# Inverse norms by a power on GpSimd, first loads in a new order, and a stack of transfers shared by two queues

## The chip, the cores and the metric

The kernel runs on one Trainium2 chip, on all 8 cores, each with 4 of the 32 sequences. There is no exchange between cores. The metric is the device time of the slowest core in microseconds. Before the change it is 410.24 us, the median of 3 runs (409.46 to 412.83).

## The reference, cut to what matters

The reference is a model of two blocks on x (32 x 256 x 128). Block 0 is adaptive-norm attention with 16 heads of 8 (rotary, windowed), then a layer of 8 small experts. Block 1 is a gated linear recurrence with a small feed-forward and then a local transformer of 2 layers with 8 heads of 64. In the local attention queries and keys are divided by their norms:

```
l2norm(t) = t / clip(norm(t, axis=-1), 1e-12)
q = l2norm(to_heads(h @ wqkv, q)) * q_scale;  k = l2norm(...) * k_scale
q, k = rotary_xpos(q, k)
o = softmax(mask(8 * q k^T)) v;   x = x + o @ wo
x = x + (a * gelu(g)) @ w2 + b2,  (a, g) = layernorm(shift(x)) @ w1 + b1
```

## The kernel before

Each core holds four batches b of 256 tokens, two tiles of 128. The work has three parts, each written as a set of stages for each engine: `block0_attention` (names a_), `middle` (experts and recurrence, f_) and `block1_local` (l_). A stage is a small function called for one batch, or in local attention for one unit i of 8 (two layers of four batches), c = 0 to 3 being the query and key halves of the two token tiles. Every engine has a table of stages with a place for each call, and `in_turn` (L66) issues all its calls in the order of places. So each engine's order is fixed by hand-written numbers, and a stage that waits holds up all behind it on its engine. The stages wait on semaphores only.

At the start SP issues the loads: cT, the first part of the modulation weights (wmod), the identity, vec, the rotation factors (rope, with an access pattern whose outermost dimension is 4), their bias columns (turned), all six attention weights (w) in one, the tokens of batch 0 (x), the mask, tokens of batches 1 to 3, and the rest of wmod. `load_late` (L268) issues the ten loads of the middle part. DVE begins with memsets (L582 to L584), then takes statistics (`measure`, L602) and normalises (L615); POOL takes the inverse root with a power (L735). TensorE transposes (xT), makes the query product (`proj_q`, L356), DVE rotates (L632), TensorE makes the key product (`proj_k`, L365), DVE rotates, POOL adds (`add_terms`, L706) and takes the low half (`low_half`, L712), ScalarE the high half (L782). SP then copies these halves into stacked operands by 15 transfers for a batch (`stack`, L271): 3 to k_dense and 12 to q_apart, which POOL has cleared (L741). Scores (L379) wait for all of them. For each quad of heads a row of negated maxima follows (`row`, L286). TensorE fills its idle places with products of zeros (`stay_warm`, L337).

In local attention ScalarE squares each product (L2283), DVE rotates it and sums the squares by head into l_ss (L2057 to L2066), ScalarE takes the root (L2288), DVE clips and takes the reciprocal l_rn (L2071, L2075). POOL multiplies the keys by it (`unit_keys`, L2210), DVE the negated maxima (L2095), and ScalarE's exponential takes it as scale (L2306). POOL also splits the inputs (L2191, L2194), adds the rotated terms (L2201) and divides the probabilities by their sum (L2217). [...]

## Time and profile before

| what | before |
|---|---|
| median of 3 runs | 410.24 us |
| profiled execution, its own time | 409.23 us |
| its span, slowest core (7) | 407.5 us |
| spans of the 8 cores | 398.8 to 407.5 us |
| mean granted clock of TensorE, core 7 | 0.933 |
| PE, DVE, ACT, POOL busy | 340.1, 273.4, 262.0, 190.2 us |

Busy times are of one core; share of busy time is an average over stages with different limits. The time is that of the slowest core and holds a little more than its span. The granted clock is the share of full speed at which TensorE was allowed to run.

### The profile page before, as it was taken

To read this page: it belongs to the slowest core of one execution; us is meant where nothing else is said; L and a number is where in the kernel's file an instruction comes from. 1 tells how busy PE (TensorE), PEld (TensorE's weight loads), DVE (VectorE), ACT (ScalarE), POOL (GpSimd) and SP (SyncE) were. 2 spreads that over 40 slices of the span, in tenths; PEclk is the share of its full clock that TensorE was granted. 3 is DMA by queue.
4 is the path that set the end of the run, shared out by engine and by line. 5 is a ranking of instruction groups with operands and counts; after the bars stand their busy time and mean duration, and the time that the engine had idled before them with its cause. 6 is when DMAs were issued, how large, how long until landed. Compare 5 with 4: busy or idle time off the path is not lost.

```text
span 407.5 us, 8456 instructions; the slowest of 8 cores (398.8 to 407.5 us)
## 1 busy us (share of the span) xinstructions
PE 340.1 (83%) x2968; PEld 252.8 (62%) x2968; DVE 273.4 (67%) x680; ACT 262.0 (64%) x632; POOL 190.2 (47%) x222
## 2 busy tenths in 40 slices
PE   4187788999999979978668689899989777999995
PEld 1154556666777657655455467678967555777884
DVE  3326655565866554577989999653698998855265
ACT  1130154365668675568879898989443799988832
POOL 3133145173435434244764866642455685635420
PEclk9565999999999995799989999999988999899999
DMA  5712020101000810001005003110012120011001
GB/s 109 173 44 74 6 71 29 62 2 68 13 2 7 264 29 0 1 2 39 13 15 168 14 2 101 41 41 2 14 39 80 45 60 2 2 40 40 2 2 51
DMA packets 16565, 18.03 MB, mean 44 GB/s; under 512 B 3730, under 2 KB 13196, under 8 KB 16524
## 3 DMA queue, kind: packets, MB, share of 16 engines
q1 hardware_dynamic: 16524, 17.49, 15.0%
q8 instruction: 24, 0.39, 0.4%
q14 instruction: 17, 0.14, 0.1%
HBM read 7.46 MB, written 0.52 MB: 20 GB/s over the span
## 4 chain that ended last, share of the span: by engine, by line
PE 43%; DVE 22%; issue 12%; POOL 8%; ACT 8%; DMA 4%; SPq 1%; DVEq 0%; POOLq 0%; ACTq 0%
DVE l_mx L2091 3%; PE bank L1942 3%; DMA x_tok<-in_x 3%; PE bank L1891 3%; DVE l_ss L2066 2%; DVE l_ra L2057 2%; PE bank L1835 2%; ACT l_probs L2306 2%; PE bank L439 2%; PE bank L1876 2%; PE bank L460 2%; DVE l_qkT L2083 2%; POOL l_qk L2201 2%; DVE l_rb L2061 2%; PE bank L175 2%
## 5 line engine op out<-in xcount | busy, mean ns | idle before, releaser
L2306 ACT ACTIVATE l_probs<-bank,l_negm,l_rn 128x128 f32<-128x128 f32 x128 | 56.7, 462 | 1.6 <-DVE l_negm L2095 1.4
L2217 POOL TENSOR_TENSOR l_probs<-l_probs,l_rec 128x512 f32<-128x512 f32 x32 | 33.5, 1056 | 34.5 <-DVE l_rec L2103 34.5
L728 POOL TENSOR_SCALAR_AFFINE_SELECT a_probs<-a_probs 128x512 f32<-128x512 f32 x48 | 29.9, 643 | 40.1 <-ACT a_probs L804 39.8
L2201 POOL TENSOR_TENSOR l_qk<-l_ra,l_rb 128x512 f32<-128x512 f32 x32 | 40.8, 1279 | 13.9 <-DVE l_rb L2061 13.8
L645 DVE TENSOR_REDUCE a_negm<-bank 128x2 fp32r<-128x512 f32 (+1 forms) x48 | 32.0, 687 | 15.4 <-PE bank L395 9.3
L1751 PE MATMUL bank<-l_wsplit,l_hsplit 128*128 128x512 f32 x96 | 31.2, 442 | 2.9 <-DVE l_rb L2061 2.6
L804 ACT ACTIVATE a_probs<-bank 128x512 f32<-128x512 f32 x48 | 26.8, 594 | 9.8 <-PE bank L439 9.5
L1805 PE MATMUL bank<-ident,l_qk 128*128 128x128 f32 x128 | 20.0, 278 | 15.7 <-DVE l_qkT L2083 14.6
L2091 DVE TENSOR_REDUCE l_mx<-bank 128x4 f32<-128x512 f32 x32 | 21.8, 681 | 13.9 <-PE bank L1835 13.8
L1805 PEld LDWEIGHTS bank<-ident,l_qk 128*128 128x128 f32 x128 | 14.2, 141 | 21.0 <-issue 9.5
L2306 ACT ACTIVATION_READ_ACCUMULATOR l_probs<-bank,l_negm,l_rn 128x1 f32 x128 | 26.7, 209 | 0.0
L114 PE MATMUL bank<-still 128*128 128x512 bf16 x70 | 25.4, 443 | 1.3 <-DVE still L671 1.3
L2283 ACT ACTIVATE l_sq<-bank 128x512 f32<-128x512 f32 x32 | 18.9, 600 | 10.8 <-PE bank L1751 10.5
L2320 ACT ACTIVATE l_pT<-bank 128x512 f32<-128x512 f32 x32 | 19.2, 600 | 8.0 <-PE bank L1852 6.9
L2083 DVE COPY l_qkT<-bank 128x512 f32<-128x512 f32 x32 | 21.8, 681 | 1.9 <-PE bank L1805 1.7
L1942 PE MATMUL bank<-l_xsplit,l_w1split 128*128 128x256 f32 (+1 forms) x144 | 21.8, 294 | 1.2 <-DVE l_hm L2132 1.2
L2210 POOL TENSOR_TENSOR l_qk<-l_qk,l_rn 128x512 f32<-128x512 f32 x16 | 16.7, 1046 | 12.7 <-DVE l_rn L2075 12.4
L1751 PEld LDWEIGHTS bank<-l_wsplit,l_hsplit 128*128 128x128 f32 x96 | 17.1, 198 | 8.2 <-DVE l_rb L2061 3.2
L2057 DVE TENSOR_TENSOR l_ra<-bank,l_cos 128x512 f32<-128x512 f32 x32 | 21.6, 676 | 0.6 <-ACT l_sq L2283 0.5
L2061 DVE TENSOR_TENSOR l_rb<-bank,l_sin 128x512 f32<-128x512 f32 x32 | 21.7, 678 | 0.0
L2066 DVE TENSOR_REDUCE l_ss<-l_sq 128x8 f32<-128x512 f32 x32 | 21.5, 673 | 0.0
L1852 PE MATMUL bank<-ident,l_probs 128*128 128x128 f32 x128 | 20.2, 280 | 1.4 <-ACT l_pT L2320 1.2
(271 smaller groups left out, 953.9 us busy)
## 6 DMA issues: line engine op xcount, KB each, us to landing
l_hv<-l_hsplit SPq DMA_DIRECT2D x8, 256.0 KB, 2.4
l_ve<-l_v SPq DMA_DIRECT2D x8, 256.0 KB, 3.2
a_k_dense<-a_qk_halves SPq DMA_DIRECT2D x12, 128.0 KB
a_q_apart<-a_qk_halves SPq DMA_DIRECT2D x48, 32.0 KB
l_wqkv<-in_wqkv SPq DMA_DIRECT2D x2, 768.0 KB, 5.4
l_hs<-l_h SPq DMA_DIRECT2D x8, 128.0 KB, 2.0
l_ve<-l_v SPq DMA_DIRECT2D x8, 128.0 KB, 3.1
l_w<-in_w SPq DMA_DIRECT2D x2, 341.0 KB, 5.0
```

The source lines that it names most:

```text
L645: nc.vector.tensor_reduce(negm[:, p, h:h + n, 0 if k == 0 else 1], sbank[at % 2][:, :].rearrange("p (h k) -> p h k", h=n), axis=AX_X, op=A ...
L728: nc.gpsimd.affine_select(heads, heads, [[0, QUAD], [later, P]], ALU.is_ge, 0.0, base=0, channel_multiplier=-later).then_inc(s_keep, 1)
L1751: last = nc.tensor.matmul(bank[:, :], x[:, p, hh, t * P:(t + 1) * P], wsplit[:, wh, m, :], start=n == 0, stop=n == SPLIT - 1)
L1805: last = nc.tensor.transpose(trbank[:, k * P:(k + 1) * P], qk[:, p, c, 2 * k:2 * k + 2, :].rearrange("p h d -> p (h d)"), g.ident[:, :])
L1942: last = nc.tensor.matmul(upbank[turn(p, k)][which][0:size[k], 0:S], w1split[:, wh, hidden(k, which)], xsplit[:, p, xh, :], start=n == 0, ...
L2057: nc.vector.tensor_tensor(ra[:, c % 2, :, :], src, cos[:, i // B, t, m, :].unsqueeze(1).to_broadcast([P, H1, DH1]), ALU.mult).then_inc(s_r ...
L2061: nc.vector.tensor_tensor(halves(rb[:, c % 2, :, :]), halves(src)[:, :, ::-1, :], sin[:, i // B, t, m, :].rearrange("p (i d) -> p i d", i= ...
L2083: nc.vector.tensor_copy(qkT[:, p, m, :, t * P:(t + 1) * P], trbank[:, :].rearrange("p (k s) -> p k s", k=PAIRS)).then_inc(s_trc, 1)
L2091: nc.vector.tensor_reduce(mx[:, p, c, :], sbank[c % 2][:, :].rearrange("p (k s) -> p k s", k=PAIRS), axis=AX_X, op=ALU.max, negate=True).t ...
L2201: nc.gpsimd.tensor_tensor(qk[:, p, c, :, :], ra[:, c % 2, :, :], rb[:, c % 2, :, :], ALU.add).then_inc(s_sum, 1)
L2217: nc.gpsimd.tensor_tensor(probs[:, c, :, :], probs[:, c, :, :], rec[:, p, c, :].unsqueeze(2).to_broadcast([P, PAIRS, P]), ALU.mult).then_i ...
L2306: last = nc.scalar.activation(probs[:, c, k, :], sbank[c % 2][:, k * P:(k + 1) * P], ACT.Exp, bias=negm[:, p, c, k:k + 1], scale=rn[:, p, ...
```

## The change

The first loads are in another order: x of batch 0, the query weights, cT, identity, first wmod, key weights, query rope, turned, key rope, x of batch 1, x of batch 2, value and output weights, mask, x of batch 3, vec, the rest of wmod. The weights are three loads in place of one, and rope eight in place of one, each of 32 partitions and one side. The regrouping of weights on ScalarE is in two parts. Of the 15 stacking transfers of batch 0, six are issued by ScalarE. `load_late` follows the stack of batch 0. In local attention `root` (ScalarE) and `inverse` (DVE) go; DVE clips the sum of squares at 1e-24 and POOL takes it to the power -0.5. All tables of places are new; those of the start and of the inverse norms are shown.

```diff
-                 (w[:, :, :].rearrange("p m e -> p (m e)"), I["w0"], in_w), (g.vec[:, :], I["vec"], in_vec),
-                 (rope[:, :, :].rearrange("p m s -> p (m s)"), I["rope0"].rearrange("(r n) m s -> n r (m s)", n=QUAD), in_rope),
+                 (w[:, 4:6, :].rearrange("p m e -> p (m e)"), I["w0"][:, 4 * D:6 * D], in_w), (g.vec[:, :], I["vec"], in_vec),
+                 (w[:, 0:2, :].rearrange("p m e -> p (m e)"), I["w0"][:, 0:2 * D], in_wq),
...
+                 (w[:, 2:4, :].rearrange("p m e -> p (m e)"), I["w0"][:, 2 * D:4 * D], in_wk)]
...
+        def load_rope(of_k, arrived):
+            def stage(_, p):
+                by_group = I["rope0"].rearrange("(r n) m s -> n r m s", n=QUAD)
+                for n in range(QUAD):
+                    sp.dma_start(rope[n * GROUP:(n + 1) * GROUP, 2 * of_k:2 * of_k + 2, :],
+                                 by_group[n, :, 2 * of_k:2 * of_k + 2, :]).then_inc(arrived, 16)
...
                 for n in range(QUAD):
-                    at = part * GROUP + n * DH0
-                    sp.dma_start(apart[at:at + DH0, p, :, n, :].bitcast(F32), ...
+                    if b or n < QUAD - SHARE:
+                        query_rows(sp, p, part, of_q, n, s_stack)
...
-            (load(0), 0, (0,)),
-            (load(1), 0, (1,)),
-            (load(2), 0, (7,)),
...
+            (load(0), 0, (2,)),
+            (load(1), 0, (4,)),
+            (load(2), 0, (0,)),
+            (load(3), 0, (3,)),
+            (load(4), 0, (11,)),
+            (load(5), 0, (14,)),
+            (load(6), 0, (1,)),
+            (load(7), 0, (7,)),
...
-            (stack, 0, (15, 18, 22, 28,)),
-            (row(0), 0, (16, 21, 26, 31,)),
-            (load_late, 0, (14,)),
+            (stack, 0, (17, 21, 25, 31,)),
+            (row(0), 0, (19, 24, 29, 34,)),
+            (load_late, 0, (18,)),
+            (load(14), 0, (5,)),
+            (load_rope(0, in_rope), 0, (6,)),
+            (load_rope(1, in_rope_k), 0, (8,)),
...
-            (xT, 0, (15, 25, 38, 104,)),
-            (proj_q, 0, (18, 26, 39, 108,)),
-            (proj_v, 0, (23, 36, 76, 138,)),
-            (scores(0), 0, (41, 78, 115, 171,)),
+            (xT, 0, (15, 33, 61, 113,)),
+            (proj_q, 0, (17, 39, 65, 117,)),
+            (proj_v, 0, (21, 54, 99, 148,)),
+            (scores(0), 0, (46, 83, 122, 179,)),
...
-            (clear, 0, (0, 5,)),
-            (inverse_root, 0, (1, 2, 6, 16,)),
+            (clear, 0, (1, 5,)),
+            (inverse_root, 0, (0, 4, 6, 15,)),
...
+        def stack_too(b, p):
+            after(act, s_hi, b)
+            after(act, s_lo, b)
+            after(act, s_zero, p)
+            for part, (of_q, _) in enumerate(OF):
+                for n in range(QUAD - SHARE, QUAD):
+                    query_rows(act, p, part, of_q, n, s_stack_too)
...
+            (regroup, 0, (1, 2,)),
+            (modulate, 0, (3, 6, 12, 38,)),
+            (copy_v, 0, (5, 11, 36, 57,)),
+            (stack_too, 0, (7,)),
+            (high_half, 0, (4, 8, 23, 49,)),
...
-        def inverse(i, p):
-            since(dve, s_root, i)
-            nc.vector.tensor_scalar(ss[:, p, :, :], ss[:, p, :, :], 1e-12, None, ALU.max).then_inc(s_clip, 1)
-            since(dve, s_clip, i)
-            since(dve, s_exp, i - 2, CH)
-            since(dve, s_kn, i - 2, T)
-            nc.vector.reciprocal(rn[:, p, :, :], ss[:, p, :, :]).then_inc(s_rn, 1)
+        def clip(i, p):
+            since(dve, s_ss, i, CH)
+            nc.vector.tensor_scalar(ss[:, p, :, :], ss[:, p, :, :], 1e-24, None, ALU.max).then_inc(s_clip, 1)
...
-            (inverse, 0, (191, 211, 225, 247, 295, 305, 327, 342,)),
+            (clip, 0, (189, 207, 227, 243, 292, 307, 327, 344,)),
...
+            (copy_qk(0), 0, (192, 211, 230, 245, 296, 313, 331, 342,)),
+            (copy_qk(1), 0, (194, 213, 231, 249, 298, 315, 333, 349,)),
+            (maxima(2), 0, (209, 228, 244, 260, 311, 329, 347, 361,)),
+            (maxima(3), 0, (210, 229, 246, 263, 312, 330, 348, 363,)),
...
+        def inverse_norms(i, p):
+            if i == 0:
+                since(pool, const_set, 0)
+            since(pool, s_clip, i)
+            since(pool, s_negm, i - 2, CH)
+            since(pool, s_exp, i - 2, CH)
+            nc.gpsimd.tensor_tensor(rn[:, p, :, :].rearrange("p c h -> p (c h)"), ss[:, p, :, :].rearrange("p c h -> p (c h)"),
+                                    power[:, 0:1].to_broadcast([P, CH * H1]), ALU.pow).then_inc(s_rn, 1)
...
+            (add_terms(3), 0, (109, 118, 134, 145, 167, 175, 187, 201,)),
+            (inverse_norms, 0, (110, 119, 131, 142, 168, 176, 191, 198,)),
+            (unit_keys(0), 0, (111, 120, 132, 143, 169, 177, 192, 199,)),
+            (unit_keys(1), 0, (112, 121, 135, 147, 170, 179, 193, 202,)),
...
-        def root(i, p):
-            since(act, s_ss, i, CH)
-            nc.scalar.activation(ss[:, p, :, :], ss[:, p, :, :], ACT.Sqrt).then_inc(s_root, 1)
```

## Rows read from the trace of the kernel before

**Rows 1.** Spans of the cores: core, span, mean granted clock.

```profile
core 7: 407.5 us, clock 0.933
```

**Rows 2.** SP's queue in order of time: start us, us, what it issues.

```profile
0.81 0.44 SPq L265 DMA_DIRECT2D a_cT<-in_cT  x1
4.64 0.58 SPq L265 DMA_DIRECT2D x_tok<-in_x  x1
17.74 0.42 SPq L914 DMA_DIRECT2D m_w<-in_w_rec  x1
29.66 0.69 SPq L279 DMA_DIRECT2D a_k_dense<-a_qk_halves  x1
37.48 3.12 SPq L283 DMA_DIRECT2D a_q_apart<-a_qk_halves  x4
```

**Rows 3.** DVE in order of time; in brackets the idle time before, and its releaser.

```profile
5.17 0.11 DVE L584 MEMSET a_v_aug<- 128x64 f32 x1
15.35 0.49 DVE L608 BATCH_NORM_STATS2 a_raw<-x_tok 128x6 f32<-128x128 f32 x2 [10.06 <-DMA x_tok<-in_x]
```

**Rows 4.** Stretches: length, busy times, granted clock, DMA share, GB/s.

```profile
12.00:14.00 2.00, 0.00 (x0) 0.00 (x0) 0.00 (x0) 0.00 (x0) 0.00 (x0) 0.50 0.40 101
```

**Rows 5.** DMA issues by tensor: KB each, us from issue to landing.

```profile
a_w<-in_w SPq DMA_DIRECT2D x1, 384.0 KB, 10.6
a_cT<-in_cT SPq DMA_DIRECT2D x1, 4.0 KB, 2.0
```

**Rows 6.** All engines in order of time, 0 to 52 us.

```profile
20.13 2.07 PE L361 MATMUL bank<-a_hT,a_wqk 128*128 128x256 f32 x4 [0.56 <-ACT a_hT L778]
...
25.29 0.88 DVE L632 SCALAR_TENSOR_TENSOR a_rot<-bank,a_turned,a_rope 128x256 f32<-128x256 f32 x2 [2.17 <-PE bank L368]
...
28.31 1.27 POOL L717 TENSOR_TENSOR a_qk_halves<-a_rot,a_qk_halves 128x512 fp32r<-128x512 f32 x1 [0.80 <-ACT a_qk_halves L785]
...
29.52 3.51 POOL L741 MEMSET a_q_apart<- 97x4096 f32 x1
...
42.92 1.13 PE L361 MATMUL bank<-a_hT,a_wqk 128*128 128x256 f32 x4 [0.66 <-ACT a_hT L778]
...
44.14 0.75 PE L395 MATMUL bank<-a_k_dense,a_q_apart 96*128 96x128 f32 x4
...
49.12 1.53 SPq L289 DMA_DIRECT2D a_q_apart<-a_negT  x2
```

**Rows 7.** Stretches: PE, PEld, DVE, ACT, POOL busy, clock, DMA share, GB/s.

```profile
220.00:240.00 20.00, 15.76 (x222) 11.36 (x222) 19.12 (x43) 18.59 (x52) 14.23 (x15) 1.00 0.15 41
```

**Rows 8.** ScalarE and DVE in order of time, local attention.

```profile
202.50 0.67 DVE L2066 TENSOR_REDUCE l_ss<-l_sq 128x8 f32<-128x512 f32 x1
203.36 0.23 ACT L2288 ACTIVATE l_ss<-l_ss 128x32 f32<-128x32 f32 x1
206.60 0.35 DVE L2075 RECIPROCAL l_rn<-l_ss 128x32 f32<-128x32 f32 x1
...
255.79 0.68 DVE L2066 TENSOR_REDUCE l_ss<-l_sq 128x8 f32<-128x512 f32 x1
257.15 0.35 DVE L2075 RECIPROCAL l_rn<-l_ss 128x32 f32<-128x32 f32 x1
```

**Rows 9.** ScalarE's table loads by line: busy us, mean ns.

```profile
L2288 ACT ACT_TABLE_LOAD x7 | 9.0, 1283 | 0.1
L2306 ACT ACT_TABLE_LOAD x7 | 9.0, 1283 | 0.1
```

**Rows 10.** POOL by line and form: busy us, mean ns, idle before.

```profile
L2201 POOL TENSOR_TENSOR l_qk<-l_ra,l_rb 128x512 f32<-128x512 f32 x32 | 40.8, 1279 | 13.9 <-DVE l_rb L2061 13.8
...
L2210 POOL TENSOR_TENSOR l_qk<-l_qk,l_rn 128x512 f32<-128x512 f32 x16 | 16.7, 1046 | 12.7 <-DVE l_rn L2075 12.4
...
L2194 POOL TENSOR_TENSOR l_hsplit<-l_hs,l_hsplit 128x256 fp32r<-128x256 f32 x8 | 5.8, 731 | 0.6
...
L2226 POOL TENSOR_TENSOR l_rstd<-l_var,l_power 128x2 f32<-128x2 f32 x8 | 5.5, 693 | 11.5 <-ACT l_var L2348 11.5
```

More of the change, by code:

```diff
@@ L226, in block0_attention @@
     y = sb("y0", [P, 2, S])
-    in_c, in_first, in_mod, in_vec, in_ident, in_w, in_rope, in_mask = (
-        sem("in_" + n) for n in "c first mod vec ident w rope mask".split())
+    in_c, in_first, in_mod, in_vec, in_ident, in_wq, in_wk, in_w, in_rope, in_rope_k, in_mask = (
+        sem("in_" + n) for n in "c first mod vec ident wq wk w rope rope_k mask".split())
     in_x = [sem(f"in_x{b}") for b in range(B)]
@@ L277, in stack @@
             after(sp, s_ST, b - 2, 12)
-            for part, (of_q, of_k) in enumerate(((2, 1), (0, 1), (2, 3))):
+            for part, (of_q, of_k) in enumerate(OF):
                 sp.dma_start(dense[part * GROUP:(part + 1) * GROUP, p, :, :].bitcast(F32),
@@ L366, in proj_k @@
             after(pe, s_rope, b, 4, 2)
+            if b == 0:
+                after(pe, s_wqk, 1)
             for j, m in enumerate(("k", "kr")):
@@ new lines, in tensor @@
+            (neg_t(2), 0, (64, 116, 165, 214,)),
+            (scores(10), 0, (68, 119, 169, 209,)),
+            (scores_t(4), 0, (72, 124, 161, 216,)),
+            (scores(11), 0, (69, 120, 172, 213,)),
+            (scores_t(5), 0, (74, 126, 164, 220,)),
+            (values(0), 0, (73, 118, 168, 218,)),
+            (scores_t(6), 0, (84, 130, 182, 231,)),
+            (back(0), 0, (75, 121, 171, 223,)),
+            (values(1), 0, (81, 132, 176, 237,)),
+            (neg_t(3), 0, (78, 127, 174, 227,)),
@@ new lines, in tensor @@
+            (scores_t(7), 0, (85, 131, 183, 232,)),
+            (back(1), 0, (82, 134, 181, 242,)),
+            (scores_t(8), 0, (88, 135, 186, 235,)),
+            (values(2), 0, (93, 140, 195, 244,)),
+            (scores_t(9), 0, (89, 138, 187, 240,)),
+            (scores_t(10), 0, (91, 143, 192, 241,)),
+            (back(2), 0, (96, 144, 200, 248,)),
+            (scores_t(11), 0, (92, 146, 198, 246,)),
+            (values(3), 0, (108, 151, 206, 251,)),
+            (back(3), 0, (111, 159, 210, 253,)),
@@ L694, in vector @@
[L694 to L702 removed]
+            (rotate(0), 0, (5, 14, 27, 48,)),
+            (rotate(1), 0, (6, 15, 32, 53,)),
@@ L703, in vector @@
+            (maxima(10), 0, (29, 47, 69, 94,)),
+            (maxima(11), 0, (30, 50, 71, 98,)),
+            (divide(0), 0, (31, 49, 70, 103,)),
+            (divide(1), 0, (33, 56, 76, 113,)),
+            (divide(2), 0, (39, 60, 89, 117,)),
+            (divide(3), 0, (45, 64, 95, 120,)),
+            (modulations, 0, (26,)),
+            (gated_bias, 0, (52,)),
+            (add, 0, (65, 79, 105, 123,)),
+            (stats, 0, (66, 84, 106, 124,)),
         )
@@ L1348, in vector @@
+            (out_clip, 0, (143, 156, 175, 185,)),
+            (out_scale, 0, (146, 161, 179, 190,)),
+            (combine, 0, (150, 167, 183, 196,)),
+            (outer, 0, (154, 169, 186, 202,)),
+            (out_add, 0, (160, 172, 188, 205,)),
+            (out_stats, 0, (162, 174, 191, 208,)),
         )
@@ new lines, in tensor @@
+            (qk_t(3), 0, (343, 363, 376, 395, 452, 470, 484, 498,)),
+            (scores(1), 0, (348, 365, 383, 399, 457, 473, 490, 506,)),
+            (probs_t(0), 0, (353, 369, 390, 403, 461, 479, 497, 509,)),
+            (probs_t(1), 0, (357, 378, 393, 406, 465, 483, 500, 512,)),
+            (values(0), 0, (360, 380, 396, 409, 468, 489, 502, 515,)),
+            (probs_t(2), 0, (361, 382, 397, 408, 469, 487, 503, 514,)),
+            (probs_t(3), 0, (366, 384, 400, 411, 474, 491, 507, 516,)),
```

584 lines of the change are left out of this document (266 added, 318 removed).

## The prediction, made before the change was run

> **What bounds the kernel now.** I read the spans of all cores first. The slowest core spans 407.5 us at a mean granted clock of 0.933 [rows 1], in an execution that took 409.2 us as a whole, 1.0 below the median of the runs, 410.24. The sum below is made against 409.2, and 1.0 is added at the end.
>
> Then I read the start of the kernel, where the diff moves most. The loads are issued by SP one behind the other, the first at 0.81 us and the tokens of batch 0 eighth, at 4.64 [rows 2]. DVE has finished its opening memsets at 5.28 and takes the first statistics at 15.35, having idled 10.06 us for exactly these tokens [rows 3]. They were not short of bandwidth all that time: from 12 to 14 us the DMA engines were 0.40 busy at 101 GB/s and no engine computed [rows 4]. The 4 KB of cT landed 2.0 us after its issue, but the weights w0, which stand just behind the one-piece rope load, took 10.6 us [rows 5].
>
> From the statistics on there is one chain: query product at 20.13, rotation, key product, second rotation at 25.29, sum and low half on POOL until 28.31 + 1.27 = 29.58 [rows 6]. Then SP issues the 15 stacking transfers of batch 0, the first at 29.66, the last group ending at 37.48 + 3.12 = 40.60 [rows 2]: 10.94 us, 0.73 us each. The first scores of batch 0 start at 44.14, right behind the query product of batch 2 at 42.92 [rows 6]. I call that start, 44.14, the marker. Products of 128x256 take 2.07 us for four at 20.13 and 1.13 at 42.92: the first at half the granted clock (1.2 GHz), the second at full (2.4 GHz) [rows 6].
>
> Late in the kernel, local attention, eight units (two layers of four batches), keeps DVE at 19.12 and ScalarE at 18.59 of 20 us, POOL at 14.23 [rows 7]. DVE sets the pace and ScalarE nearly does.
>
> **The change part by part.**
>
> *First loads.* Tokens of batch 0 are now the first issue, at 0.81. With between 2.0 us (cT) and 10.6 us (w0) from issue to landing [rows 5] they land between 2.8 and 11.4. I take the low end, because nothing is in front of them; at the low end DVE's own memsets, until 5.28, are the later wait. The gain is 15.35 - 5.28 = 10.1 us, at the other end 4. What is late next is the modulation weight (fifth issue, about 2.8), the key weights, and the rope factors. Eight rope loads replace one and the weights become three loads, so SP issues 9 more pieces; at about 0.5 us each the query rope and its bias columns are issued by 6.6 us and the key rope by 9. The rotation needs them at about 11 and 13. At 2.0 us of landing they are there; at 10.6 us, rope for the queries would land at 14.5 and the rotation would wait 3.5 us. I take zero, since each new piece is short, and keep 3.5 for the range. One rule bears on that: the Trainium skill, "DMA: Bandwidth & Descriptors", section "Why a DMA increments its semaphore by 16 and not by 1", says a transfer runs on as many DMA engines, 16 at most, as divide the outermost dimension of both its sides. The old rope load has an outermost 4 there and each new one 32, so by that rule the old one sat on 4 engines and held up what stood behind it there, and the new ones use all 16; the wait would then be zero, where the longest landing row gives 3.5. The half-idle DMA engines at 12 to 14 us agree with it.
>
> *The chain behind it.* Unchanged work from 15.35 to 29.58 is 14.2 us. TensorE now has warming products up to the first real one, which starts some 10 us earlier, so I expect the full clock there: two groups of four products fall from 2.07 to 1.13 each, 1.9 us. The span becomes 12.3 us, and the low half ends at about 5.3 + 12.3 = 17.6. POOL's clear of the first stack (3.51 us [rows 6]) now stands behind the first power, from about 7, and ends before its first sum is due at 13; I cost it at nothing, and 0 is its price as long as the load is early.
>
> *Six of fifteen stacking transfers on ScalarE.* SP's nine take 9 x 0.73 = 6.6 us, until 24.2. ScalarE's six stand behind the modulation of batch 1, which needs POOL's power (0.69), the normalisation, the transpose and its own 0.56: about 20.2. Six at SP's 0.73 are 4.4, so until 24.6. Nothing due is queued behind them on ScalarE: next is the high half of batch 1, whose sum comes later. The end of issue moves from 11.0 to 7.0 us behind the low half. Before, the marker came 3.5 us behind the last issue, partly since TensorE was still in batch 2's products; the new order has those later, and I take 2.4. Marker: 24.6 + 2.4 = 27.0 instead of 44.1, a gain of 17.
>
> *What is given back.* Batch 2's transpose and query product and batch 1's values, done before the marker until now, come behind it: about 0.44 + 1.13 + 0.6 = 2.2 us of TensorE. The ten middle loads, of which the last was issued at 17.74 [rows 2], now stand between the stack and the first row transfer, which was issued at 49.12, 5 us behind the marker [rows 6]. Their issue, 4.7 us, fits in between; their data, 512 KB at the end, may hold the 4 KB row up by 0 to 1.5 us; I take 0.8. So 17.0 - 2.2 - 0.8 = 14.0 us reach the end, with 7 and 17 as ends. They reach it because work behind the marker is a chain across engines in one fixed order, with no timed event in it.
>
> *Inverse norms.* Removed per unit: a root of 0.23 us on ScalarE and a reciprocal of 0.35 on DVE [rows 8]. With no root between the exponentials, the seven table loads before it go, and about five of the seven before the exponentials, 1.283 us each [rows 9]: 12 x 1.283 + 1.8 = 17.2 us off ScalarE. Off DVE go 2.8 us. Added per unit: one power on POOL over 128x32. Its duration, X, is in no row. Below it is bounded by the power over 128x2, 0.69 us. Above: a difference of 128x256 takes 0.73 and a sum of 128x512 1.28, so 2.1 ns an element and 0.18 fixed; if all the rest of the 0.69, 0.51, were for two elements, 32 would cost 8.2 + 0.2 = 8.4 us [rows 10]. I take 2.5, about the geometric mean of the two and nearer the low end: the upper one leaves nothing for entering the power's own code, while every arithmetic row of POOL shows a fixed share. If it is more, the copy behind the scaled keys of unit 2 is late first, as the new order puts only two maxima and one copy ahead of it. POOL's own work in a unit is 4 sums of 1.28, 6 products of 1.05 (2 for keys, 4 of the same shape for probabilities) and 2 splits of 0.73, 12.9 us [rows 10]. Three units took 257.15 - 206.60 = 50.6 us, 16.9 each [rows 8], so POOL holds 3.9 us more per unit before it sets the pace.
>
> The wait: from the end of the last sum of squares to the end of the reciprocal it is 206.95 - 203.17 = 3.8 us in unit 0 and 257.50 - 256.46 = 1.0 in unit 3 [rows 8]. With X = 2.5 it is 0.18 + 2.5 + 0.1 = 2.8: even on the mean. What queues behind the waiting power on POOL are the scaled keys and the next normalisations; DVE's maxima times rn wait too. So of this part I count DVE's 2.8 us whole and ScalarE's relief, 0 to 17, at 2: 4.8.
>
> **Sum.** 409.2 - 14.0 - 4.8 = 390.4, plus 1.0 for the median: **391**.
>
> **Rivals.**
> *The power costs no more than an addition.* Then X = 0.69 + 30 x 0.0021 = 0.75 [rows 10], the wait falls by 1.8 us a unit, and half of eight of these, 7, are not all covered: I count 3, giving 388. For it: no row of POOL's arithmetic is dearer per element. Against: the power over two elements already costs 0.5 more than POOL's fixed share. The Trainium skill, "GPSIMD Engine Reference", section "Elementwise — side-by-side cycle accounting", has 2.6 cycles of 1.2 GHz per element for this instruction; by that X is an estimated 0.76, and the additions agree with it (2.1 ns against 2.2). Chance 0.20.
> *POOL becomes the bound (the other side).* Place: the power between the sums and the scaled keys, in every unit. Price: 8 x (X - 3.9). At X = 8.4 that is 36 us, so 391 + 36 = 427. It eats the 18.8 us won from X = 6.3 on; between 3.9 and 6.3 the time is 391 to 410. For it: the upper bound is linear in what the row shows. Against: it needs a code with no fixed cost. Chance 0.13, half of it slower than before.
> *The start fades.* TensorE is near its bound behind the marker and all orders are laid anew; if only half of the 14 arrives: 398. Against: fillers are among these products. Chance 0.17.
> *The loads don't do what they say.* The rope lands 3.5 us late: 394.5; with x late by 6 as well, 400. Chance 0.05.
>
> **The numbers.** Forecast 0.45. Own ranges: 385 to 397 for forecast and cheap power, 396 to 404 where the start fades, 392 to 427 for POOL. Low end 382: 17 instead of 14 and 7 more from ScalarE's relief. High end 403: a faded start with half a local gain; beyond it lies most of POOL's case. A measurement of this kernel can tell about 1% from none. Faster by over 1% (below 406.1): 0.45 + 0.20 + 0.16 + 0.05 + 0.02 = 0.88, taken as 0.87; slower 0.07; within 1% 0.06.
>
> **What would show it.** Right: statistics of batch 0 at about 5.3; marker at 26 to 28; SP's nine stack issues some 7 us long and six on ScalarE beside them; no table load at a root; a power of 2 to 3 us; DVE still over 18 of 20 us in local attention. Wrong: DVE idle on the tokens or on rope behind 5.3; a first row transfer landing over 2 us late; a power above 4 us with POOL at 19 of 20; half clock granted where the warming products stand.

## The result, and the profile after

The changed kernel takes 433.9 us (median of four runs, 432.5 to 437.3), the kernel before 409.85: ratio 1.061, 95% interval 1.053 to 1.069. It is slower by 24 us where 391 was forecast, and outside the range of 382 to 403. Medians below are of all runs of a kernel; the ratios leave disturbed runs out, so they decide where the two differ.

Spans of the cores in the profiled execution (span, mean granted clock), as in [rows 1]:

```profile
core 2: 429.9 us, clock 0.911
core 3: 432.0 us, clock 0.903
```

All cores are slow alike, so core 3 stands for them. POOL by line and form (busy us, mean ns, idle before), the groups that answer to [rows 10]:

```profile
L2252 POOL TENSOR_TENSOR l_rn<-l_ss,l_power 128x32 f32<-128x32 f32 x8 | 44.0, 5496 | 7.1 <-DVE l_ss L2107 6.9
L2233 POOL TENSOR_TENSOR l_qk<-l_ra,l_rb 128x512 f32<-128x512 f32 x32 | 40.7, 1276 | 12.8 <-DVE l_rb L2097 12.7
L2242 POOL TENSOR_TENSOR l_qk<-l_qk,l_rn 128x512 f32<-128x512 f32 x16 | 16.5, 1042 | 0.9
```

The first is the new row: the power that the prediction called X takes 5.5 us, not 2.5. It is the dearest single instruction that POOL has, for 32 elements per partition, where a sum over 512 takes 1.28. POOL's idle time ahead of the scaled keys fell from 12.7 [rows 10] to 0.9, so whoever waits for keys now waits for POOL.

POOL in order of time in two places of local attention (start us, us, ...):

```profile
192.25 5.43 POOL L2252 TENSOR_TENSOR l_rn<-l_ss,l_power 128x32 f32<-128x32 f32 x1 [0.18 <-DVE l_ss L2107]
...
211.71 1.27 POOL L2233 TENSOR_TENSOR l_qk<-l_ra,l_rb 128x512 f32<-128x512 f32 x1 [0.49 <-DVE l_rb L2097]
213.10 5.43 POOL L2252 TENSOR_TENSOR l_rn<-l_ss,l_power 128x32 f32<-128x32 f32 x1
218.60 2.04 POOL L2242 TENSOR_TENSOR l_qk<-l_qk,l_rn 128x512 f32<-128x512 f32 x2
220.60 1.04 POOL L2258 TENSOR_TENSOR l_probs<-l_probs,l_rec 128x512 f32<-128x512 f32 x1
```

From one power to the next are 20.9 us; to the fourth, at 257.18, three units take 64.9, or 21.6 each, against 16.9 before [rows 8]. The longest waits (who waits for whom: us in total, times, longest) name who pays:

```profile
DVE l_qkT L2115 <- PE bank L1841: 40.4, 13, 5.6
PEld bank L1841 <- POOL l_qk L2242: 33.9, 7, 5.4
PE bank L1841 <- POOL l_qk L2242: 31.7, 7, 5.1
```

TensorE's transposes of the keys wait for POOL seven times in eight units, up to 5.4 us, and DVE's copies wait for those transposes. The second and the third line are the same wait, seen at the two halves of one engine (PEld loads the weights, PE multiplies). The stretches (PE, PEld, DVE, ACT, POOL busy, granted clock, DMA share, GB/s) that answer to [rows 7]:

```profile
220.00:240.00 20.00, 16.36 (x201) 12.02 (x199) 14.15 (x29) 15.03 (x47) 15.41 (x12) 0.84 0.33 93
340.00:360.00 20.00, 15.23 (x198) 11.34 (x198) 15.45 (x33) 14.13 (x49) 17.08 (x14) 0.91 0.17 48
```

DVE fell from 19.1 to 14.2 of 20 us, ScalarE from 18.6 to 15.0, and POOL, which others now wait for, shows 15 and 17. No engine is full: a unit's chain goes through POOL's one queue in order, and everybody else waits in turn. That POOL's queue is what costs is a reading so far; the experiments below test it.

The start of the kernel is the second reading. DVE, POOL and TensorE in order of time:

```profile
5.16 0.23 DVE L633 BATCH_NORM_STATS2 a_raw<-x_tok 128x6 f32<-128x128 f32 x1
7.03 3.51 DVE L644 TENSOR_SCALAR a_xhat<-x_tok,a_moments,a_rstd 128x128 f32<-128x128 f32 x2
22.10 3.58 DVE L644 TENSOR_SCALAR a_xhat<-x_tok,a_moments,a_rstd 128x128 f32<-128x128 f32 x2 [2.75 <-POOL a_rstd L760]
...
6.89 3.51 POOL L766 MEMSET a_q_apart<- 97x4096 f32 x1
22.02 3.51 POOL L766 MEMSET a_q_apart<- 97x4096 f32 x1
...
11.95 2.07 PE L382 MATMUL bank<-a_hT,a_wqk 128*128 128x256 f32 x4 [0.23 <-ACT a_hT L804]
27.78 4.41 PE L339 MATMUL bank<-a_silu_c,a_wmod 128*128 128x4 f32 x20
32.04 2.05 PE L382 MATMUL bank<-a_hT,a_wqk 128*128 128x256 f32 x4
37.70 0.75 PE L420 MATMUL bank<-a_k_dense,a_q_apart 96*128 96x128 f32 x4
```

The statistics stand at 5.16, as forecast. But two scalings of 128x128 that should take 0.6 us take 3.5, twice, and each time end with a memset on POOL. The query product is at half the granted clock (2.07 us), and the marker, the first scores of batch 0, at 37.70: a gain of 6.4 us, not of 17.

**The account.** I split both spans at the first sum of local attention and at the last one. Before: first sum 196.5, last 356.3, span 407.5. After: 182.4, 381.6, 432.0. So the part ahead gained 14.1 us, local attention lost 39.4 (199.2 against 159.8), the tail gained 0.8: 39.4 - 14.1 - 0.8 = 24.5, the difference of the spans. These are the sums of the slowest core of each kernel. Core by core, local attention lost 39 to 42 us; the gain ahead of it differs more between cores, and the account of the prediction comes back to it.

### The profile page after: what moved, and what is told of

Its sections match the earlier page's. It is cut to its first block, busy times and chain, and to the rows that moved or that the text cites. A ratio compares the mean times of both kernels' runs of the same rounds, so it can differ in the third digit from the quotient of the medians.

```text
span 432.0 us, 8452 instructions; the slowest of 8 cores (427.7 to 432.0 us)
## 1 busy us (share of the span) xinstructions
PE 352.6 (82%) x2970; PEld 260.6 (60%) x2970; DVE 272.9 (63%) x672; ACT 243.5 (56%) x610; POOL 235.2 (54%) x230
## 4 chain that ended last, share of the span: by engine, by line
PE 37%; POOL 24%; issue 13%; DVE 10%; ACT 7%; SPq 5%; DMA 3%; POOLq 0%; ACTq 0%; DVEq 0%
POOL l_rn L2252 10%; POOL l_qk L2233 5%; SPq L250 3%; PE bank L1888 3%; PE bank L1787 2%; PE bank L1841 2%; PE bank L1871 2%; PE bank L1927 2%; PE bank L1978 2%; POOL l_qk L2242 2%; PE bank L1912 2%; POOL l_probs L2258 2%; PE bank L464 2%; DVE a_xhat L644 2%; PE bank L1989 1%
## 5 line engine op out<-in xcount | busy, mean ns | idle before, releaser
L1841 PE MATMUL bank<-ident,l_qk 128*128 128x128 f32 x128 | 25.3, 332 | 36.4 <-POOL l_qk L2242 31.7
L2252 POOL TENSOR_TENSOR l_rn<-l_ss,l_power 128x32 f32<-128x32 f32 x8 | 44.0, 5496 | 7.1 <-DVE l_ss L2107 6.9
L2233 POOL TENSOR_TENSOR l_qk<-l_ra,l_rb 128x512 f32<-128x512 f32 x32 | 40.7, 1276 | 12.8 <-DVE l_rb L2097 12.7
L2115 DVE COPY l_qkT<-bank 128x512 f32<-128x512 f32 x32 | 22.0, 686 | 40.5 <-PE bank L1841 40.4
L1841 PEld LDWEIGHTS bank<-ident,l_qk 128*128 128x128 f32 x128 | 18.8, 172 | 41.7 <-POOL l_qk L2242 33.9
L1787 PE MATMUL bank<-l_wsplit,l_hsplit 128*128 128x512 f32 x96 | 34.5, 477 | 7.2 <-POOL l_hsplit L2226 4.4
L2325 ACT ACTIVATE l_sq<-bank 128x512 f32<-128x512 f32 x32 | 19.2, 602 | 35.8 <-PE bank L1787 35.7
L1787 PEld LDWEIGHTS bank<-l_wsplit,l_hsplit 128*128 128x128 f32 x96 | 19.1, 222 | 12.6 <-issue 8.2
L1888 PE MATMUL bank<-ident,l_probs 128*128 128x128 f32 x128 | 22.2, 300 | 2.0 <-ACT l_pT L2358 1.7
L1871 PEld LDWEIGHTS bank<-l_qkT 64*64 64x64 f32 x640 | 16.7, 144 | 9.0 <-issue 9.0
L2102 DVE TENSOR_REDUCE l_ss<-l_sq 128x8 f32<-128x512 f32 x32 | 21.6, 674 | 0.0
```

Source lines behind the costliest of these rows:

```text
L1787: last = nc.tensor.matmul(bank[:, :], x[:, p, hh, t * P:(t + 1) * P], wsplit[:, wh, m, :], start=n == 0, stop=n == SPLIT - 1)
L1841: last = nc.tensor.transpose(trbank[:, k * P:(k + 1) * P], qk[:, p, c, 2 * k:2 * k + 2, :].rearrange("p h d -> p (h d)"), g.ident[:, :])
L1871: last = nc.tensor.matmul(sbank[odd][out, to], qkT[rows, p, 0, k, q * WIN1:(q + 1) * WIN1], qkT[rows, p, 1, k, first * WIN1:(first + n) * ...
L1888: last = nc.tensor.transpose(ptbank[:, k * P:(k + 1) * P], probs[:, c, k, :], g.ident[:, :])
L2233: nc.gpsimd.tensor_tensor(qk[:, p, c, :, :], ra[:, c % 2, :, :], rb[:, c % 2, :, :], ALU.add).then_inc(s_sum, 1)
L2252: nc.gpsimd.tensor_tensor(rn[:, p, :, :].rearrange("p c h -> p (c h)"), ss[:, p, :, :].rearrange("p c h -> p (c h)"), power[:, 0:1].to_bro ...
```

## The experiments

The theory after this reading: the power's 5.43 us costs some 40 us, the start brings 14. Rivals: the new orders cost it, or the power costs only what exceeds POOL's room of 3.9 us a unit, the prediction's own rule.

**The power alone, in the kernel before.**

```diff
-            (root, 0, (163, ...
-            nc.vector.reciprocal(rn[:, p, :, :], ss[:, p, :, :]).then_inc(s_rn, 1)
+            (inverse_norms, 0, (110.5, 118.5, 129.5, 139.5, 162.5, 170.5, 184.5, 190.5,)),
```

> The kernel before, with its loads and its orders, and only the inverse norms changed: the clip on DVE, the power over 128x32 on POOL ahead of the scaled keys, no root and no reciprocal. Theory (the power of 5.43 us is what costs): local attention ran 39 us longer in the changed kernel than before (last sum 381.6 - first 182.4 against 356.3 - 196.5), so here 410 + 39 = 449 us, range 440 to 458, and no gain from the vanished table loads. Rival A (the new orders cost, not the power): within 3 us of 410. Rival B (only the power's excess over POOL's slack counts, 8 x (5.43 - 3.9) = 12 us): 420 to 424.

Measured: 453.4 us, ratio 1.107 (1.102 to 1.112). The power alone costs 43 us, with loads and orders as before. Its first sum of local attention stands at 197.6 (before 196.5), its last at 400.8 (356.3). The 453.4 lie in the range of the theory and far from both rivals.

**Root and reciprocal put back in the changed kernel.**

```diff
-            (inverse_norms, 0, (110, 119, ...
+            (root, 0, (165.5, 178.5, 193.5, 209.5, 259.5, 267.5, 276.5, 297.5,)),
```

> The changed kernel, with root on ScalarE and reciprocal on DVE put back in place of clip and power; loads and orders as changed, the root standing at four fractional places behind the fourth square. Theory (the power costs 39, the start gains 14): 434 - 39 = 395 us, range 390 to 401, with table loads back at 14. Rival A (the new orders cost): above 420. Rival B (12 us for the power): 420 to 424.

Measured: 415.7 us, ratio 1.010 (1.004 to 1.017). That is in none of the three ranges: 18 us of the loss came back, not 39. Local attention takes 182.3 us from first to last sum, where the orders of before give 159.8. POOL's wait for the reciprocal is 24.4 us, against 12.4 [rows 10]:

```profile
POOL l_qk L2246 <- DVE l_rn L2111: 24.4, 7, 5.9
```

The new orders and this way through three engines don't fit each other. Whether better places for the root would mend it I did not try, so this run tells only that the orders can't be judged apart from the norms.

**A cheap operation in the power's place.**

```diff
-                                    power[:, 0:1].to_broadcast([P, CH * H1]), ALU.pow).then_inc(s_rn, 1)
+                                    power[:, 0:1].to_broadcast([P, CH * H1]), ALU.subtract).then_inc(s_rn, 1)
```

> The changed kernel with a difference over the same 128x32 on POOL in place of the power, so the inverse norms are left out (squares clipped at 0.25, plus 0.5); every wait and place stays. The difference should take about 0.25 us. Theory (duration of the power is all that costs): 434 less 39 and less a little more for the table loads that stay away: 392 us, range 385 to 398, and POOL's waits at the scaled keys gone. Rival (orders or the longer path over two engines cost): above 405.

Measured: 392.8 us, ratio 0.959 (0.954 to 0.963). The row of the same line:

```profile
L2252 POOL TENSOR_TENSOR l_rn<-l_ss,l_power 128x32 f32<-128x32 f32 x8 | 2.5, 308 | 6.2 <-DVE l_ss L2107 6.0
```

This kernel leaves out the inverse norms. With every wait and place as in the changed kernel, the power's duration alone is worth 433.9 - 392.8 = 41.1 us.

A rival was not written down: that the power costs by stretching what DVE does beside it. The changed kernel's rows speak against it. The power of 213.10 us runs until 218.53, and under it DVE had:

```profile
213.72 0.17 DVE L141 TENSOR_SCALAR stat<-stat 128x2 f32<-128x2 f32 x1
215.32 0.17 DVE L2127 TENSOR_TENSOR l_negm<-l_mx,l_rn 128x4 f32<-128x4 f32 x1
215.40 0.68 DVE L2115 COPY l_qkT<-bank 128x512 f32<-128x512 f32 x1
```

Over the whole of local attention that copy takes 0.69 us with the power and 0.68 with the cheap operation.

**The loads alone, in the kernel before** (new order and pieces, six of the first stacking transfers on ScalarE).

> The kernel before with root, reciprocal and all orders of TensorE, DVE and POOL as before; only the loads in the new order and pieces and six of the first fifteen stacking transfers on ScalarE. Theory (the loads alone start the chain early): statistics of batch 0 at 5.3 us, marker 6 to 12 us earlier than 44.1, time 396 to 404. Rival A (the gain needs the new orders): 406 to 411. Rival B (the start does not carry to the end): within 2 us of 410 although the marker is over 5 us earlier.

Measured: 403.2 us, ratio 0.984 (0.979 to 0.989): a gain of 7 us that needs no new order. The marker is at 36.9.

**The power moved behind the keys, where nobody waits for it.**

```diff
+            nc.gpsimd.tensor_tensor(spare[:, :], rn[:, p, :, :]..., power[:, 0:1]..., ALU.pow)
+            (occupied, 0, (112.5, 121.5, 135.5, 147.5, 170.5, 179.5, 193.5, 202.5,)),
```

> The changed kernel with the difference in place of the power (inverse norms left out, as in the run before), and a power over 128x32 into a spare tile behind the scaled keys of each unit: nobody waits for it, only POOL's queue is held 5.43 us. Theory A (occupation: POOL's queue is what the power costs, wherever it stands): 434 us, 428 to 438. Theory B (the chain: the power costs because the scaled keys wait for it, and POOL has room otherwise): the excess over 3.9 us of room in eight units, 393 + 12 = 405, 398 to 410.

Measured: 426.4 us, ratio 1.041 (1.035 to 1.046), 2 us under theory A's range and 16 over theory B's. Of the 41 us, 33.6 remain although no instruction waits for the result. The longest wait for POOL in local attention is now the one for the product that normalises the probabilities, which the power stands ahead of in the queue; with the cheap operation alone it was 2.7 us in all:

```profile
PEld bank L1889 <- POOL l_probs L2263: 18.3, 9, 4.0
```

So some four fifths of the price is occupation of POOL's queue; the other fifth I put down to the longer way of the keys.

**Half of the power.**

```diff
-            nc.gpsimd.tensor_tensor(rn[:, p, :, :]..., ALU.pow).then_inc(s_rn, 1)
+            for c, op in ((0, ALU.pow), (half, ALU.subtract)):
```

> The changed kernel with the power over 128x16 (half of the inverse norms) and the difference over the other half (those inverse norms left out): about 2.9 + 0.2 = 3.1 us on POOL in place of 5.43, near the 2.5 us of the forecast. Theory (every us of the power costs each of eight units a us): 392.8 + 8 x (3.1 - 0.25) = 416 us, 411 to 420. Rival (the forecast's rule: POOL has 3.9 us of room per unit, below which the power is free): 393 to 397.

Measured: 412.4 us, ratio 1.009 (1.003 to 1.015). POOL's pair of instructions, 16 in eight units:

```profile
L2254 POOL TENSOR_TENSOR l_rn<-l_ss,l_power 128x16 f32<-128x16 f32 x16 | 25.3, 1600 | 7.1 <-DVE l_ss L2107 7.0
```

25.3 / 8 = 3.16 us a unit cost 412.4 - 392.8 = 19.6 us. Even a power under 3.9 us isn't free: 6.9 us of time for each us of it from 0.3 to 3.16, and 9.2 from there to 5.5. By the first slope the forecast's own X of 2.5, for which its rule of 3.9 us of room charged nothing, would have cost some 15 us.

**The same work in four small pieces.**

```diff
+                nc.gpsimd.tensor_tensor(spare[:, c * H1:(c + 1) * H1], one[:, 0:1]..., power[:, 0:1]..., ALU.pow)
+            (occupied(0), 0, (122.5, ...   # one behind each normalise_p
```

> The changed kernel with the difference in place of the power (inverse norms left out), and in place of one power over 128x32 behind the scaled keys four powers over 128x8 per unit into a spare tile, one behind each product that normalises probabilities; nobody waits for them. Each should take 0.3 + 8 x 0.158 = 1.6 us, together 6.4 us per unit, more than the 5.43 of the one piece that gave 426.4. Theory A (POOL's time as such is short): 393 + 8 x 6.4 x 0.8 = 434 or more. Theory B (POOL has room of about 3.9 us a unit, but only in its small gaps while it waits for DVE; one long piece holds up what is queued behind it): 393 + 8 x (6.4 - 3.9) = 413, 400 to 418.

Measured: 413.5 us, ratio 1.008 (1.004 to 1.011), as theory B gives it. In POOL's groups and the stretch:

```profile
L2258 POOL TENSOR_TENSOR l_spare<-l_one,l_power 128x8 f32<-128x8 f32 x32 | 53.1, 1659 | 0.0
L2265 POOL TENSOR_TENSOR l_probs<-l_probs,l_rec 128x512 f32<-128x512 f32 x32 | 33.3, 1039 | 9.3 <-DVE l_rec L2136 9.3
...
220.00:240.00 20.00, 16.02 (x211) 12.49 (x210) 16.11 (x36) 15.26 (x52) 19.70 (x19) 1.00 0.33 94
```

53.1 us of powers in pieces of 1.66 cost 20.7 us, 43.4 us in pieces of 5.43 cost 33.6. The pieces go where POOL waited for DVE's reciprocals. With the cheap operation alone that wait was 26.5 us in 14 gaps, the longest 3.6, and here it is 9.3:

```profile
POOL l_probs L2258 <- DVE l_rec L2135: 26.5, 14, 3.6
```

POOL now shows the 19.7 of 20 that the prediction gave as the sign of saturation. So the room was there as gaps of one to a few us, and a piece of 5.43 is longer than any of them. The two runs differ in the place of the powers too: the long one stands ahead of the products that normalise, a short one behind each. No run has the long power at a short one's place, so size and place aren't told apart.

**What the power costs by width.** A series at the end of POOL's order, power and product in turn.

> The same kernel as in the run with the start set anew, with a series at the end of POOL's order into a spare tile: power and product over 128x1, 2, 4, 8, 16, 32 and 64, and the power over 32 and 64 partitions by 32 elements. Theory (a cost per element, paid by each partition alike): power 0.38 + 0.158 us per element, so 0.54, 0.69, 1.0, 1.6, 2.9, 5.4, 10.5 us, the product 0.17 to 0.35, and 32 partitions as long as 128. Rival (a fixed cost above some width, or a cost by partitions): the steps are not in proportion, or 32 partitions take a quarter.

POOL by form; where a row counts x2, the mean is over one power and one product:

```profile
L2259 POOL TENSOR_TENSOR l_spare<-l_spare,l_power 128x64 f32<-128x64 f32 x2 | 10.8, 5406 | 0.0
L2259 POOL TENSOR_TENSOR l_spare<-l_spare,l_power 128x32 f32<-128x32 f32 x2 | 5.6, 2826 | 0.0
L2262 POOL TENSOR_TENSOR l_spare<-l_spare,l_power 32x32 f32<-32x32 f32 x1 | 5.4, 5405 | 0.0
L2259 POOL TENSOR_TENSOR l_spare<-l_spare,l_power 128x8 f32<-128x8 f32 x2 | 1.8, 918 | 0.0
L2259 POOL TENSOR_TENSOR l_spare<-l_spare,l_power 128x2 f32<-128x2 f32 x2 | 0.9, 451 | 0.0
```

32 partitions take as long as 128, and each element per partition costs (10.8 - 5.6) / 32 = 0.16 us, product included. The theory holds at the widths shown.

**The second clear of the stack moved** (from the kernel with only the loads changed).

```diff
         def clear(n, p):
+            if n:
+                after(pool, s_xhat, 0)
-            (clear, 0, (0, 5,)),
+            (clear, 0, (0, 1.5,)),
```

> The kernel with only the loads changed (403.2 us), with POOL's second clear of the stack taken from behind batch 0's low half into POOL's gap behind the first power, once DVE has normalised batch 0. Theory (a memset on POOL holds DVE's scalings up until it ends): the scalings at 22.5 us fall from 3.3 to 0.2 us, the key product of batch 1 and all behind it come 2.8 earlier, marker 36.9 - 2.8 = 34.1, time 400 to 402. Rival (their length is their own, or it is hidden): they stay at 3.3 us or the marker stays within 0.5 of 36.9, time 403.

Measured: 401.1 us, ratio 0.975 (0.963 to 0.988), marker 34.4. DVE's three scalings of the modulations, with the clear where it was and with it moved:

```profile
22.53 3.27 DVE L597 TENSOR_SCALAR mod<-mod 128x4 f32<-128x4 f32 x3
```

```profile
21.91 0.41 DVE L597 TENSOR_SCALAR mod<-mod 128x4 f32<-128x4 f32 x3
```

Three scalings of four elements took 3.27 us beside the memset and 0.41 without. The marker came 2.5 earlier. The gain in time, 2 us, lies within the intervals, so what this clear costs the whole is not shown in this kernel.

**More of the start set anew, on the same base.** The diff moves DVE's first modulations ahead of the statistics of batch 1, the other modulations behind its values, and batch 2's products behind the first scores.

> As the run before, and also: the first modulations on DVE ahead of the statistics of batch 1 (which wait for its tokens until 11.1 us), the other modulations of TensorE and DVE behind batch 1's values, and batch 2's transpose and query product behind the first four scores. Theory (the marker was held by work of other batches ahead of it): first query product at 9.5 instead of 13.0, low half ends near 19, stack issued until 26, marker at 28 to 30, and of the 7 to 9 us some 5 reach the end: 395 to 399. Rival (what is moved is given back behind the marker, as all of it must be done before the middle): 400 to 403 although the marker is early.

Measured: 406.9 us, ratio 0.991 (0.987 to 0.995): 6 us worse than the run before, and above both ranges. The marker is at 32.0 on the slowest core, the first transposed scores at 49.5 instead of 43.2. ScalarE's copies of the maxima stand behind the modulation and high half of batch 2 in its order, and those now came at 40.5 and 40.9. This was my oversight in the edit, of the kind that the prediction warned of: what is queued behind the waiting instruction. So this run can't say what an early marker is worth.

**Again, with batch 2 left in its place** and the first rotation of batch 0 ahead of the statistics of batch 1.

> The kernel with the loads changed and the clear moved (401.1 us), and also: DVE takes the first modulations and the first rotation of batch 0 ahead of the statistics of batch 1, and the other modulations of TensorE and DVE stand behind batch 1's values; batch 2's transpose and query product stay ahead of the scores, so that ScalarE's copies of the maxima wait for nothing new. Theory: query product at 9.4, first rotation at 10.6, low half ends at 17 to 18, stack issued until 25, marker at 27 to 29, first transposed scores at 36 to 38, time 401.1 - 5 = 394 to 398. Rival (the start is no longer what the end hangs on): marker early, time 399 to 403.

**The same with all 15 transfers on SP.**

> As the run before, with all 15 stacking transfers of batch 0 on SP, none on ScalarE. Theory (one issue of 0.73 us behind the other is what the marker waits for): the last issue ends 6 x 0.73 = 4.4 us later at most, marker 0 to 4 us later (ScalarE's six were issued beside batch 1's chain and ended near SP's), time 1 to 3 us more. Rival (batch 1's and 2's chain is what the marker waits for): marker and time within 0.7.

Measured: 398.5 and 399.4 us, ratios 0.962 (0.956 to 0.969) and 0.964 (0.958 to 0.969). The marker missed its 27 to 29 in the first (34.2 on core 3, 32.7 on core 7) and stands at 32.4 in the second. The first time is 0.5 us above its range. The share of ScalarE moves nothing that can be measured in these kernels: batch 2's query product, at 31.95 on core 3, stands directly ahead of it. The first query product stood at 9.44 and took 1.13 us. The low half was late for another reason, ScalarE's wait for the vectors, which are among the last loads issued:

```profile
15.83 0.20 ACT L1450 ACTIVATE f_tiny<-vec 128x1 f32<-128x1 f32 x1 [6.45 <-DMA vec<-in_vec]
```

**The vectors loaded earlier.**

> Norms as before, loads changed, clear moved, DVE's order set anew at the start (398.5 us), and the small vectors loaded ahead of batch 1's tokens instead of last but two. There ScalarE waited for them until 15.8 us, and behind that wait stood its copy of batch 0's values and the high half, so that the low half ended at 20.0 where its inputs allow 17. Theory: the high half at 16.1, stack issued from 17.5 to 24, marker 2 us earlier, time 396 to 398. Rival (the marker waits for batch 1 and 2): within 0.7 of 398.5.

Measured: 396.8 us, ratio 0.964 (0.959 to 0.969), marker 29.5 to 32.0 over the cores. Not to be told from the runs without it. These three are the fastest kernels of the study that compute everything, about 3.7% faster than before.

**In the changed kernel itself: both clears moved.**

```diff
-            (clear, 0, (1, 5,)),
+            (clear, 0, (-1, 1,)),   # the second waits for batch 0's scalings
```

> The changed kernel, power included, with POOL's two clears of the stack moved: the first ahead of the first power as before, the second into POOL's gap behind it, once DVE has normalised batch 0. Theory (the two memsets stretched DVE's scalings at 7.03 and 22.10 us from 0.6 to 3.5 us each and so held the whole chain): scalings of 0.6 us, query product at 9.0 instead of 11.95, low half ends at 18 instead of 21.4, marker 37.7 - 5.9 = 31.8, half of it at the end: 428 to 431. Rival (the marker waits for TensorE's modulations and for loads): marker above 35.5.

Measured: 425.8 us, ratio 1.036 (1.031 to 1.042), 8.1 us better than the changed kernel. DVE, TensorE, POOL, SP and ScalarE's queue in order of time:

```profile
7.24 0.60 DVE L644 TENSOR_SCALAR a_xhat<-x_tok,a_moments,a_rstd 128x128 f32<-128x128 f32 x2
17.36 0.60 DVE L644 TENSOR_SCALAR a_xhat<-x_tok,a_moments,a_rstd 128x128 f32<-128x128 f32 x2 [2.75 <-POOL a_rstd L760]
...
9.09 1.13 PE L382 MATMUL bank<-a_hT,a_wqk 128*128 128x256 f32 x4 [0.44 <-ACT a_hT L806]
27.24 0.75 PE L420 MATMUL bank<-a_k_dense,a_q_apart 96*128 96x128 f32 x4
...
15.39 1.26 POOL L742 TENSOR_TENSOR a_qk_halves<-a_rot,a_qk_halves 128x512 fp32r<-128x512 f32 x1 [0.80 <-ACT a_qk_halves L822]
...
21.65 1.37 SPq L250 DMA_DIRECT2D a_q_apart<-a_qk_halves  x2
...
18.58 4.70 ACTq L250 DMA_DIRECT2D a_q_apart<-a_qk_halves  x6
```

The marker is at 27.24, where the prediction had 27.0 and my own expectation for this run 31.8; the time is below its range of 428 to 431. The places of the two clears were the whole of the 10.5 us. The scalings that they stretched account for 5.9 directly. The rest came with the clock: with them TensorE idled 2.58 us ahead of the first transpose and was granted 0.50 behind it, from 12 to 16 us; without them the first products ran at full clock.

**And the modulations behind the first four scores.**

> As the run before, with TensorE's other modulations (4.4 us at half the granted clock, ahead of batch 1's query product) behind the first four scores. Theory: what is left between the last stacking issue and the first scores is that work; marker 27 to 29, near the forecast's 27; time 426 to 431. Rival (batch 1's chain over DVE and POOL holds the marker by itself): marker within 1 of the run before.

Measured: 430.1 us, ratio 1.048 (1.043 to 1.054), 4.3 worse. The marker is the same, 26.8: in both kernels TensorE waits there for the last of the stack's transfers, not for the modulations. Behind it the clock changed. Two kernels' stretches, first with the modulations moved, then with the clears alone:

```profile
34.00:40.00 6.00, 6.00 (x25) 4.74 (x25) 1.38 (x2) 1.01 (x3) 0.00 (x0) 0.50 0.00 1
```

```profile
34.00:40.00 6.00, 5.68 (x47) 3.91 (x46) 5.18 (x19) 2.63 (x6) 2.14 (x3) 1.00 0.20 72
```

TensorE had idled 4.29 us ahead of the scores instead of 1.17, and worked at 1.2 GHz until 40 us. The modulations took 4.37 us there and 2.59 where they stood; the first transposed scores came at 43.0 instead of 35.7. Part of that is the clock and part the modulations themselves, which now stand ahead of the rest of the scores; the run doesn't separate the two.

**The same with the cheap operation, and last the two causes alone taken away.**

> As the run before, with the difference in place of the power (inverse norms left out). With it stand all terms of the forecast's sum except the power's price. Theory (start and norms add up): 392.8 less what the run before gains against 433.9; 386 to 390. Rival (the start's gain fades in what follows): 391 to 393.

> The changed kernel with both causes taken away and nothing else: POOL's clears moved (marker 27.2 and 8.1 us faster with the power in it) and the difference in place of the power (inverse norms left out). Theory (the two terms add): 392.8 - 8.1 = 384.7, or 425.8 - 41.1 = 384.7; 382 to 388. Rival (they overlap, as a late start is partly hidden once POOL no longer holds local attention): 389 to 392.

Measured: 389.6 us, ratio 0.948 (0.944 to 0.952), and 383.6 us, ratio 0.934 (0.927 to 0.942). 433.9 - 383.6 = 50.3, and the two terms are 41.1 + 8.1 = 49.2: they add. With the cheap operation, moving the modulations as well costs 389.6 - 383.6 = 6.0 us. The two terms are more than the miss of 42.9, and the next section says where the difference comes from.

## Why the prediction was wrong, step by step

*The duration of the power* is the step that failed first. It was bounded by 0.69 and 8.4 and taken as 2.5; it is 5.43. The reason given for leaning to the low end was that POOL's arithmetic shows a fixed share in every row. The two elements turn out to be 0.32 of its 0.69 us, and 30 more cost 4.74. The upper bound rested on just such a cost per element and was 3 us too high, as it left 0.18 for the fixed share where the power has 0.37. The rival "as cheap as an addition" leant the other way on the same row. The Trainium skill, "GPSIMD Engine Reference", section "Elementwise — side-by-side cycle accounting", gave an estimated 0.76 us by its 2.6 cycles per element; for the power the measurement decides, 0.158 us per element against the 2.1 ns of a sum.

*POOL's room of 3.9 us* is the step that failed second, and it would have failed with the X that was taken too. The rule took busy time from period (16.9 - 12.9, which is 4.0 rather than 3.9) and called the rest free up to saturation. Measured: 19.6 us at X = 3.16, where it gives 0; 41.1 at 5.5, where it gives 8 x 1.6 = 12.8. It came out only for work in small pieces behind the products, in the one run made of it: it gave 413 and 413.5 was measured. The rival "POOL becomes the bound" named the place rightly, and its sign of a power above 4 us came, but its price began too late. Its other sign, POOL at 19 of 20, never came in the changed kernel, which reaches 17.1 at most: that sign belongs to an engine that is full, not to one in whose queue the chain stands.

*The relief of DVE and ScalarE*, 4.8 us: before, ScalarE loaded its table anew between root and exponential (ACT_TABLE_LOAD in [rows 9]). These loads went as counted, 14 to 2 at the two lines, which is the 12 of the prediction. With the cheap operation and the early start, local attention took 335.1 - 175.0 = 160.1 us, against 159.8. So the relief and the new orders together bought nothing there; which of them gave and which took isn't separated.

*The statistics of batch 0* at 5.3: right, 5.16. *The rope factors and weights in time*: right, the rotation at 14.06 waits for TensorE alone; the rival of late loads is out.

*POOL's clear at nothing*: wrong, and the cause of the late marker. The prediction looked at what POOL itself had to do next and not at DVE beside it. The trace of before showed it. A clear stands at 29.52 with 3.51 us [rows 6], and this is DVE beside it, three scalings of four elements:

```profile
29.65 3.42 DVE L572 TENSOR_SCALAR mod<-mod 128x4 f32<-128x4 f32 x3
```

I had used the clear's row and not this one. The Trainium skill, "SBUF — State Buffer", section "Who interferes with whom", says that VectorE and GpSimd share a pair of ports as an exclusive lock, that a tensor_scalar can take part in it, and that whoever comes first blocks the other for its whole instruction. The rows agree: memset first by 0.08 to 0.14 us each time, and the scalings end within 0.15 us of its end. Not everything on DVE is held: with the clears moved, a rotation at 10.26 us, which reads its products from PSUM, took its usual 0.88 beside the memset.

*The full clock of the first products*: wrong in the changed kernel (2.07 us, with the sign given for it, half clock where warming products stand), right once the clears were moved (1.13). It hung on the same cause.

*The stack's issue and the marker*: with the clears moved, low half until 16.65 (forecast 17.6), SP's last until 23.02 (24.2), ScalarE's until 23.28 (24.6), marker 27.2 (27.0). In the changed kernel itself each of these is 3.6 to 10.7 us late.

*What is given back*, 3.0 us, so that 14.0 reach the end: 14.1 us reached local attention on the slowest cores, and that agreement is luck. The marker brought 6.4 where 17 was forecast. From there to the first sum of local attention the changed kernel takes 144.7 us where the one before takes 152.4, and most of these 7.7 aren't the work of the new orders. Before the change only cores 1, 4 and 7 take 152.4; the other five take 145.9 to 147.5. The three were granted 0.77 to 0.80 of TensorE's clock from 140 to 180 us, in the middle part, where the others have 1.00 until 160. Stretches of cores 7 and 3 before:

```profile
140.00:160.00 20.00, 17.61 (x77) 12.71 (x76) 10.70 (x38) 12.55 (x23) 6.32 (x10) 0.79 0.15 39
```

```profile
140.00:160.00 20.00, 16.46 (x91) 11.63 (x91) 12.60 (x42) 15.15 (x26) 8.18 (x14) 1.00 0.18 42
```

All cores of the changed kernel take 144.3 to 145.7 and have 1.00 in that stretch. So the orders gained 1 to 3 us there instead of costing 3, and the other 5 or so go with a stretch at a lower clock that three cores had before the change. What ended it in the changed kernel is open. Against the five other cores, the changed kernel's start gained some 9 us and not 14. With both causes away, the start brings 196.5 - 175.0 = 21.5 us between the slowest cores, the 5 or so of that stretch among them, and the tail 51.2 - 47.3 = 3.9, on every core: 383.6, where the same steps with a cheap power gave 388.

What stays open: whether the new orders could carry the root, what ScalarE's share of the stack is worth in the changed kernel, where no run puts it back on SP, and how much of the price between 3.16 and 5.5 us is due to the lower clock that the waits bring with them (0.84 in the stretch from 220 us, against 1.00).

## What to carry to other kernels

Before an operation is moved to another engine, have a row of that operation at the width it will have there; a row at another width gives only bounds, and a fixed share that other operations show is no reason to lean to the low one. Free time of an engine is room only for pieces as short as its gaps, at the places where the gaps are: in a queue kept in order, one long instruction here cost three quarters to all of its length per round although the engine ended at three quarters busy. Give a memset on POOL a cost from what DVE does beside it, and place it where DVE idles. And compare the stages of two kernels on more than the slowest core, or a stretch at another clock passes for the work of the edit.

## What the runs showed of the hardware

A power on POOL costs 0.158 us for each element of a partition, over 32 partitions as over 128: 1.66 us for 8 elements, 5.43 for 32, 10.5 for 64, where a difference over 32 takes 0.24 (the median of eight). A memset of 97x4096 on POOL (3.51 us) held DVE's scalings up until its end, two of 128x128 from 0.60 to 3.51 us and three of 128x4 from 0.41 to 3.27. The power of 5.43 us did not: a scaling of 128x2 beside it took 0.17. TensorE's granted clock was 0.50 from 28 to 40 us after it had idled for 4.29 us, with every microsecond of it busy, and 1.00 in the same stretch where it had idled for 1.17. ScalarE's table load takes 1.28 us each time, and 14 of them stood between roots and exponentials in local attention before the change.
